# A two-layer graph network: edge features dotted in the backward pass, half of the layer norm input summed there, and a double-buffered middle stage

### What is the reference?

```python
def _typed_pass(feat, W, bias, src_idx, dst_idx, etypes, norm_per_edge, n):
    proj = jnp.einsum('ni,rio->rno', feat, W)
    m = proj[etypes, src_idx] + bias
    m = m * norm_per_edge[:, None]
    return segment_sum(m, dst_idx, num_segments=n)
...
m_forward = _typed_pass(feat, Wf, forward_bias, src, dst, etypes, norm_f, n)
m_backward = _typed_pass(feat, Wb, backward_bias, dst, src, etypes, norm_b, n)
s = feat @ loop_weight
s = s + s + self_bias
return s + m_forward + m_backward
...
z = h @ W.T
logits = z[src] @ a_src + z[dst] @ a_dst + e_feat @ a_e
e = jax.nn.leaky_relu(logits, ALPHA)
m = jax.ops.segment_max(e, dst, num_segments=N)
ex = jnp.exp(e - m[dst])
alpha = ex / jax.ops.segment_sum(ex, dst, num_segments=N)[dst]
return jax.ops.segment_sum(alpha[:, None] * z[src], dst, num_segments=N)
...
x = _layernorm(x + layer0(x, ...), axis=-1)
x = _layernorm(x + layer1(x, edge_attr_64, ...), axis=-1)
```

### What was edited?

The dot product of the edge features leaves the first stage. The backward pass now loads the features in 66 pieces of 25 edges per partition and dots two pieces in each of its first 33 laps (a lap is 18 groups), stores the results to a scratch table, gathers them in the order of the attention's groups, transposes them and copies them into the fourth word of the records there. The node tile's own x, its self loop and the forward sums and biases are summed into acc_f in the backward pass, one tile a lap; the backward pass keeps three PSUM banks for its sums in place of six. The middle stage keeps two buffers of its tiles and runs its steps one tile apart; clearing acc_b goes to GpSimd and keeping one column of z to ScalarE; its weights are loaded in the backward pass. In the forward pass's first lap the projection blocks start at the seventh group. If the edges were not sorted by destination, a second path on GpSimd would dot the features in the first stage; the inputs here do not take it.

```diff
...
+                v.up(dve.memset(rec_f[:, :, 3], 0.0))
                 settle()
                 dve.sem_inc(recs_made, 1)
-                dve.sem_inc(early_done, 1)
-
-                n = v.n
-                with dve.Fori(0, EDGE_STEPS) as step:
-                    for half in range(2):
-
-                        dve.wait_ge(feat_landed[half], step * 16 + 16)
-                        dve.tensor_tensor(feat[:, half, :, :], feat[:, half, :, :],
-                                          a_edge[:, :].unsqueeze(1).to_broadcast([EDGE_ROWS, CHUNK, ED]),
-                                          ALU.mult).then_inc(vdone, 1)
-                        dve.wait_ge(vdone, step * 2 + (n + half + 1))
-                        dve.tensor_reduce(rec_f[:, bass.ds(step * 2 * CHUNK + half * CHUNK, CHUNK), 3],
-                                          feat[:, half, :, :], AX.X, ALU.add).then_inc(feat_used, 1)
-                v.n += 2 * EDGE_STEPS
-                dve.wait_ge(feat_used, 2 * EDGE_STEPS)
-                dve.sem_inc(features_dotted, 1)
...
+                def block_at(m, first=False):
+
+                    if first and m < 12:
+                        return m - 6 if m >= 6 else None
                     return m // 2 if m % 2 and m < 4 * BLOCKS else None
...
-                ps_sum = psum("ps_sum_b", [P, RING, 512], behind)
+                ps_sum = psum("ps_sum_b", [P, SUM_BANKS, 512], behind)
+                ps_loop = psum("ps_loop", [P, 512], behind)[:, 0:D]
...
+                    def load_piece(step, half):
+                        sp.dma_start(feat[:, half, :, :], feat_rows[:, bass.ds(step * 2 * PIECE + half * PIECE, PIECE), :])\
+                            .then_inc(feat_loaded[half], 16)
...
+                    with sp.Fori(1, FEAT_LAPS) as step:
+                        for half in range(2):
+                            sp.wait_ge(reduced, step * 2 + (half - 1))
+                            load_piece(step, half)
+                        for k in range(2):
+                            load_turn(step * 2 + (k - 2))
...
+                    sp.wait_ge(reduced, PIECES)
+                    sp.dma_start(plain.ap()[0:E, :].rearrange("(p c) w -> p (c w)", c=EC), feature[:, :]).then_inc(plain_stored, 16)
...
+                    def load_x(t):
+                        if not isinstance(t, int) or t:
+                            act.wait_ge(looped, t)
+                            act.wait_ge(prepared, t * 4)
+                        act.dma_start(x_rows[:, :], x_pad[bass.ds(t * P, P), :]).then_inc(x_landed, 16)
+                        act.dma_start(x_cols[:, :, :], xT_pad[:, bass.ds(t * P, P)].rearrange("(k p) n -> p k n", p=P))\
+                            .then_inc(x_landed, 16)
...
+                    def prepare(t, k):
+                        here = acc_f[:, bass.ds(t * ROW, D)]
+
+                        if k == 0:
+                            dve.wait_ge(x_landed, t * 32 + 32)
+                            dve.nop(nofuse=True)
+                            dve.scalar_tensor_tensor(here, here, inv_f[:, bass.ds(t, 1)], x_rows[:, :], ALU.mult, ALU.add).then_inc(prepared, 1)
+                        elif k == 1:
+                            dve.wait_ge(looped, t + 1)
+                            dve.wait_ge(prepared, t * 4 + 1)
+                            dve.scalar_tensor_tensor(here, ps_loop, 2.0, here, ALU.mult, ALU.add).then_inc(prepared, 1)
+                        elif k == 2:
+                            dve.wait_ge(prepared, t * 4 + 2)
+                            dve.scalar_tensor_tensor(here, bias_f[:, :], some_f[:, bass.ds(t, 1)], here, ALU.mult, ALU.add).then_inc(prepared, 1)
+                        else:
+                            dve.wait_ge(prepared, t * 4 + 3)
+                            dve.tensor_tensor(here, here, bias_s[:, :], ALU.add).then_inc(prepared, 1)
+
+                    def dot(lap, half, part):
+                        if part == 0:
+                            dve.wait_ge(feat_loaded[half], lap * 16 + 16)
+                            dve.tensor_tensor(feat[:, half, :, :], feat[:, half, :, :],
+                                              a_edge[:, :].unsqueeze(1).to_broadcast([EDGE_ROWS, PIECE, ED]), ALU.mult).then_inc(multiplied, 1)
+                        else:
+                            dve.wait_ge(multiplied, lap * 2 + (half + 1))
+                            dve.tensor_reduce(feature[:, bass.ds(lap * 2 * PIECE + half * PIECE, PIECE)], feat[:, half, :, :],
+                                              AX.X, ALU.add).then_inc(reduced, 1)
+
+                    def one_lap(lap, late=False):
+                        fixed = isinstance(lap, int)
+                        for m in range(STRIP):
+                            match_group(lap * LAP + m // RING, m % RING)
+                            if m % RING:
+                                add(lap * LAP + m // RING, m % RING - 1)
+                            elif m or not fixed or lap:
+                                add(lap * LAP + (m // RING - 1), RING - 1)
+                            if m in (3, 5, 7, 9):
+                                prepare(lap, (m - 3) // 2)
+                            if m in (4, 6, 13, 15) and not late and (not fixed or lap < FEAT_LAPS):
+                                dot(lap, m // 9, m in (6, 15))
...
+                    def loop_product(t):
+
+                        pe.wait_ge(x_landed, t * 32 + 32)
+                        if not isinstance(t, int) or t:
+                            pe.wait_ge(prepared, t * 4)
+                        for k in range(KC):
+                            last = nc.tensor.matmul(ps_loop, x_cols[:, k, :], w_loop[:, k, :], start=(k == 0), stop=(k == KC - 1))
+                        last.then_inc(looped, 1)
...
+                        if q >= SUM_BANKS:
+                            pe.wait_ge(added[q - SUM_BANKS], turn + (turn0 + 2))
+                        else:
+                            pe.wait_ge(added[q - SUM_BANKS + RING], turn + (turn0 + 1))
...
+                    def clear(t, pair, buf):
+
+                        pool.wait_ge(vnorm, t * STEPS + (PRE + 1))
+                        pool.nop(nofuse=True)
+                        pool.tensor_copy(acc_b[:, bass.ds(t * ROW, NEG_MAX + 1)], fresh[:, :])
+
+                    in_pairs(pool, [(clear, 0)])
...
-                    in_pairs(pe, [(make_z, 2), (loop_product, 0)])
+                    in_pairs(pe, [(turn_x, 0), (make_z, 1)])
...
+                    def turn_back(t, pair, buf):
+                        if not isinstance(t, int) or t >= 2:
+                            act.wait_ge(z_summed, t - 1)
+                        act.wait_ge(x1_turned, t + 1)
+                        act.activation(x1T[:, buf, :, :], ps_t[:, buf, :, :], ACT.Copy).then_inc(x1T_made, 1)
+                        act.activation(acc_f[:, bass.ds(t * ROW, D)], x1[:, buf, :], ACT.Copy).then_inc(x1_kept, 1)
 
                     def copy_z(t, pair, buf):
-                        act.wait_ge(x1_turned, t + 1)
-                        act.activation(x1T[:, :, :], ps_t[:, :, :], ACT.Copy).then_inc(x1T_made, 1)
-                        act.activation(acc_f[:, bass.ds(t * ROW, D)], x1[:, :], ACT.Copy)
-
                         act.wait_ge(z_stored[buf], pair * 16 + 16)
                         act.wait_ge(z_summed, t + 1)
-                        act.activation(z_row[:, buf, 0:COUNT + 1], ps_z[:, 0:COUNT + 1], ACT.Copy).then_inc(z_made, 1)
-
-                    in_pairs(act, [(copy_z, 2), (make_std, 1)])
+                        act.wait_ge(vnorm, t * STEPS + (PRE + 1))
+                        act.activation(acc_b[:, bass.ds(t * ROW + S_DST, 1)], ps_z[:, buf, D + 1:D + 2], ACT.Copy)
+                        act.activation(z_row[:, buf, 0:COUNT + 1], ps_z[:, buf, 0:COUNT + 1], ACT.Copy).then_inc(z_made, 1)
+
+                    in_pairs(act, [(make_std, 0), (turn_back, 1), (copy_z, 2)])
...
                     def add_up(t, pair, buf):
 
                         at = in_register(dve, t * ROW)
                         rises = in_register(dve, t * STEPS + PRE)
-                        sums_b, sums_f = acc_b[:, bass.ds(at, D)], acc_f[:, bass.ds(at, D)]
 
                         def step(k):
 
                             dve.wait_ge(vnorm, rises + k)
 
-                        dve.wait_ge(x_landed[buf], pair * 32 + 32)
-                        if not isinstance(t, int) or t:
-
-                            dve.wait_ge(x1_made, t)
+                        if not isinstance(t, int) or t >= 2:
+
+                            dve.wait_ge(x1_made, t - 1)
                         step(0)
-                        dve.scalar_tensor_tensor(h[:, :], sums_f, inv[1][:, bass.ds(t, 1)], x_rows[:, buf, :], ALU.mult, ALU.add).then_inc(vnorm, 1)
+                        dve.scalar_tensor_tensor(h[:, buf, :], acc_b[:, bass.ds(at, D)], inv_b[:, bass.ds(t, 1)], acc_f[:, bass.ds(at, D)],
```

(172 more changed lines are left out.)

239 lines of the change are left out of this document (132 added, 107 removed).

### What did one profiled run look like?

How to read it: one execution, slowest core, us unless ns; L and a number is a source line. 1 busy time by engine, 2 the same in 40 slices (tenths; PEclk the granted TensorE clock), 3 DMA queues, 4 the chain that set the end, 5 groups by cost and what they waited for, 6 DMA issues and landing times. The chain is left out here.

```text
span 8463.8 us, 108954 instructions
## 1 busy us (share of the span) xinstructions
PE 5725.3 (68%) x19498; PEld 3596.6 (42%) x19498; DVE 4347.4 (51%) x12399; ACT 2420.4 (29%) x7310; POOL 5292.6 (63%) x5430
## 2 busy tenths in 40 slices
PE   7985267777777777666666766666566666666663
PEld 3432034444444444344444444434455455545542
DVE  8864455555543333333333333337566666666666
ACT  2321011111111111100000000012566666666663
POOL 0000067777777777577777777742777777777772
PEclk9987689999999999766666666657899999999996
DMA  4444434444444545544333333352333333333344
GB/s 158 153 174 187 163 128 136 139 136 136 139 145 152 157 152 146 112 111 111 106 105 105 105 104 105 105 85 71 95 102 102 101 101 101 102 101 103 100 99 64
DMA packets 409674, 1014.98 MB, mean 120 GB/s; under 512 B 160692, under 2 KB 207796, under 8 KB 381673
## 3 DMA queue, kind: packets, MB, share of 16 engines
q0 software_dynamic: 259936, 710.20, 32.0%
q1 hardware_dynamic: 113284, 186.77, 6.1%
q10 hardware_dynamic: 36416, 117.59, 3.8%
HBM read 789.92 MB, written 224.25 MB: 120 GB/s over the span
## 5 line engine op out<-in xcount | busy, mean ns | idle before, releaser
L1631 POOL DMA_INDIRECT gathered_z<-z_table,index x1824 | 1821.0, 998 | 593.0 <-issue 487.6
L1018 POOL DMA_INDIRECT gathered_f<-table_f,index x1716 | 1709.4, 996 | 568.7 <-issue 476.7
L1315 POOL DMA_INDIRECT gathered_b<-table_b,index x1716 | 1628.0, 949 | 573.8 <-issue 473.1
L1364 PE MATMUL ps_sum_b<-gathered_b,match_b 128*128 128x257 f32 x3432 | 1473.2, 581 | 711.4 <-DMA gathered_b<-table_b,index 496.3
L1364 PEld LDWEIGHTS ps_sum_b<-gathered_b,match_b 128*128 128x128 f32 x3432 | 885.4, 281 | 1299.4 <-DMA gathered_b<-table_b,index 843.7
L1200 PE MATMUL ps_sum_f<-gathered_f,match_f 128*128 128x257 f32 x3432 | 992.0, 419 | 596.0 <-DMA gathered_f<-table_f,index 562.8
L1769 PE MATMUL ps_o<-gathered_z,probT 128*128 128x258 f32 x3648 | 1070.3, 445 | 377.1 <-ACT probT L1671 377.1
L1345 DVE TENSOR_TENSOR acc_b<-acc_b,ps_sum_b 128x257 f32 x858 | 363.9, 424 | 1397.6 <-PE ps_sum_b L1364 1395.8
L1200 PEld LDWEIGHTS ps_sum_f<-gathered_f,match_f 128*128 128x128 f32 x3432 | 640.3, 201 | 1002.4 <-DMA gathered_f<-table_f,index 616.4
L1769 PEld LDWEIGHTS ps_o<-gathered_z,probT 128*128 128x128 f32 x3648 | 750.3, 216 | 590.3 <-issue 323.1
L1078 DVE TENSOR_TENSOR acc_f<-acc_f,ps_sum_f 128x257 f32 x858 | 363.7, 424 | 1239.3 <-PE ps_sum_f L1200 1216.4
(11 more groups left out here) (255 smaller groups left out, 6268.6 us busy)
## 6 DMA issues: line engine op xcount, KB each, us to landing
table_f<-acc_b ACTq DMA_DIRECT2D x98, 1024.0 KB, 4.3
table_b<-acc_b SPq DMA_DIRECT2D x98, 1024.0 KB, 4.4
feat<-in_edge_attr_dram SPq DMA_DIRECT2D x22, 2343.8 KB
gathered_z<-z_table,index POOLq DMA_INDIRECT x1824
gathered_f<-table_f,index POOLq DMA_INDIRECT x1716
gathered_b<-table_b,index POOLq DMA_INDIRECT x1716
slots_sb_a<-sorted_f SPq DMA_DIRECT2D x456, 8.0 KB
z_table<-z_row SPq DMA_DIRECT2D x49, 129.0 KB, 2.5
```

The lines of the kernel that those rows point to most:

```text
L1018: pool.indirect_dma_start(gathered[:, q, u, 0:D], None, rows_of_f, bass.IndirectOffsetOnAxis(ap=index[:, q, u:u + 1], axis=0)).then_inc(la ...
L1315: pool.indirect_dma_start(gathered[:, q, u, 0:D], None, rows_of_b, bass.IndirectOffsetOnAxis(ap=index[:, q, u:u + 1], axis=0)).then_inc(la ...
L1364: last = nc.tensor.matmul(ps_sum[:, q, 0:COUNT + 1], match[:, q, u, :], gathered[:, q, u, 0:COUNT + 1], start=(u == 0), stop=(u == GROUP_M ...
L1631: pool.indirect_dma_start(gathered[:, q, u, 0:DENOM + 1], None, z_table.ap(), bass.IndirectOffsetOnAxis(ap=index[:, q, u:u + 1], axis=0)). ...
```

### How long did it take before?

| what | us |
|---|---|
| time, median of three runs | 8434.29 |
| the profiled execution: its own time | 8465.49 |
| the profiled execution: its span | 8463.8 |
| TensorE busy | 5725.3 (68%) |
| GpSimd busy | 5292.6 (63%) |
| VectorE busy | 4347.4 (51%) |
| ScalarE busy | 2420.4 (29%) |
| mean DMA rate over the span | 120 GB/s |

### Faster or slower?

New time over old: 0.9527, so faster.

The changed kernel takes 8028.74 us (median of four runs, 8022.86 to 8052.57) where the kernel before takes 8431.91 us in the same comparison: a ratio of 0.9527, with a 95% interval of 0.9505 to 0.9548, 403 us less.

The account below looks back on a forecast made before the run. It took the projection to bound the first stage, TensorE the middle stage and gathers the backward pass. Its sum was 8434 - 340 - 124 + 20 = 7990 us, expected between 7925 and 8065.

Parts of the forecast that it names:

- the first stage: Start to first forward gather: without the dots the projection binds, gathers start near 760 us, not 1099, gaining about 340 us.
- The assumed pace of 14 us a tile: First stage after 540 us: about 14 of 49 projected tiles remain, some 195 us at the undisturbed pace.
- The loss to the later weight load: Forward pass: loading the backward table's weights later costs a few us of the 340 us gain.
- a charge of about 15 us: Backward pass: some 300 us of moved work fits beside the gathers; late matches, three banks, slow start cost 15 us.
- The middle stage: Between backward and attention gathers: a tile falls from 5.32 to 3.0 us, set by TensorE; 49 tiles give about 114 us.
- The weights loaded ahead: Middle stage: having its weights already loaded is worth some 10 us more.
- The feared loss: Backward pass: VectorE's in-order waits stop the gather ring in 33 feature laps, adding 500 us, giving 8475; slower 0.02.

### Why was the prediction right in its main step, and wrong on what the moved work costs?

**The main cause of the gain is the first stage, -328 us of -403.** The prediction said that the feature dots alone hold that stage after 540 us, that without them the projection would bind it, and that forward gathers would start near 760 us, 340 us earlier. They start at 771.6 us. With the features taken out of the kernel before, and nothing else changed, they start at 771.2 us and the whole kernel takes 8085.96 us in place of 8427.5. Before, VectorE had 227 us of work between 540 and 1036 us and waited for feature loads for 265; in the same stretch TensorE, busy for 225 us of 496, waited 168 us for its own loads of node columns, as the waits of the kernel before show (us in total, times, longest):

```profile
DVE feat L724 <- DMA feat<-in_edge_attr_dram: 265.1, 22, 23.9
PE ps_proj L757 <- DMA xT<-in_xT_pad_dram: 167.8, 13, 13.1
```

From 540 us on the changed kernel waits 3.7 us for those columns, and its projection ends at 748 us in place of 936. The assumed pace of 14 us a tile would have ended it at 735: TensorE is busy for 148 of the 160 us after 540, at a clock of 0.95. So the 12 us that were missed lie in the projection; the hand-over from its end to the first gather takes 23.5 us, and the predicted 760 left 25 for it.

**The loss to the later weight load did not come.** The prediction took off a few microseconds for the forward pass waiting for the backward weights. The forward pass took 2365.4 us after and 2371.2 before. Its gathers took 7.6 us less in all, and GpSimd's idle time between them grew by 1.9 us, so a loss is at most of that size.

**The backward pass is the step that failed: a charge of about 15 us was 79.** The prediction let the moved dots and sums fit beside the gathers at no cost of their own, and charged only for late matches (the one-hot matrices that TensorE waits for), the three PSUM banks and a slow start. None of those is what cost: GpSimd's idle time before the backward gathers went from 573.8 to 578.2 us only. The gathers themselves became longer, from a mean of 949 to 989 ns, 69.8 us in all, because each of the 66 feature multiplies holds up one gather, by 1.05 us. Both of the multiply's operands lie in SBUF; with the small one moved to PSUM, and the multiply as long as before, the mean was 949 ns again and the kernel took 7959.13 us, 70 us less than the changed kernel. VectorE's spare time was there, as predicted; the price was paid on the engine that paces the stage. (The 2202 us that the prediction gave the old pass count 40 us of idle time ahead of the first gather; from first to last gather it took 2160.7. No term of the sum rests on that.) The Trainium skill, "SBUF — State Buffer", section "Who interferes with whom", states that a VectorE instruction with two SBUF inputs contends with a GpSimd instruction that reads SBUF, and that a reduce never does; by that rule the multiply would be expected to hold the gathers and the reduce not, and the trace agrees: the gather inside a 1.82 us multiply took 2.50 us, the one inside a 1.81 us reduce 0.95. The same section also tells of a probe in which such a two-input operation did not stall a DMA issued by GpSimd; for the indirect gathers here the measurement says otherwise, and it decides.

**The middle stage gave 143 us where 124 were predicted, and not by the mechanism that was predicted.** The old tile of 5.32 us was read as a chain through VectorE, ScalarE and back. But from the first tile's first operation to the last's VectorE was at work for 205 of 263 us, and waited for ScalarE's square root for 7.5 us in all: it was held by its own operations and the short gaps between them. The new tile was put at 3.0 us, bound by TensorE, and takes 2.71 us, bound by VectorE: its six operations are 2.11 us and the gaps between them the rest. Of the 2.61 us between these two tiles, the operations that left VectorE are nearly all: the x, self-loop and two bias sums (0.49 + 0.42 + 0.48 + 0.42 us), the clearing of acc_b (0.27) and the two single columns (0.15 + 0.15), 2.38 us together by the durations in the trace before. The first of them is the x sum of 0.49 us; the timeline before has the others in the same tile:

```profile
5791.49 0.42 DVE L1534 SCALAR_TENSOR_TENSOR h<-ps_loop,h 128x256 f32<-128x256 f32 x1
5792.65 0.48 DVE L1537 SCALAR_TENSOR_TENSOR h<-bias_f,some_f,h 128x256 f32<-128x256 f32 x1
5793.16 0.42 DVE L1540 TENSOR_TENSOR h<-h,bias_s 128x256 f32<-128x256 f32 x1
5794.25 0.27 DVE L1547 TENSOR_SCALAR acc_b<-fresh 128x258 f32 x1
5794.43 0.15 DVE L1560 TENSOR_SCALAR acc_b<-ps_z 128x1 f32 x1
5794.50 0.15 DVE L1561 TENSOR_SCALAR acc_b<-fresh 128x1 f32 x1
```

That these operations make the gain is read from the two traces; no run moved them alone. What a run did show is that VectorE's order is not the gain: with each tile's layer norm finished before the next tile's sums, and all else as in the changed kernel, it is 168.8 in place of 164.9 us between the last backward and the first attention gather, and 8037.39 us in all, 9 us more and within the spread of the two. The other doubled buffers stayed in that run, so what they are worth to TensorE and ScalarE was not measured apart. The weights loaded ahead were put at 10 us; from the last backward gather to VectorE's first step of the stage it is 23.5 us after and 32.4 before, and to the first store of z 33.5 after and 40.1 before.

**The feared loss did not come.** The strongest way to a slower end was that VectorE's in-order waits would stop the gather ring in each feature lap. The backward gathers' waits for ScalarE's copies of their indices were 100.7 us before and 102.3 after. The terms as predicted sum to -444 us, as measured to -398; the 46 us between them are 64 in the backward pass and 12 in the first stage, less 19 in the middle stage and 11 in the forward pass. That the total of 7990 us came within 39 us of the measured 8028.74 is in part luck, as misses of 76 us one way and 30 us the other offset each other.

### What carries over to other kernels?

Work moved into the idle time of a second engine is free only if it leaves the pacing engine's own instructions as long as they were: after such a move, compare the pacing engine's mean duration, not just its idle time. Where GpSimd's gathers pace a stage, try giving long VectorE operations beside them one operand in PSUM; here one copy of 64 columns was worth 70 us. The chain that holds up a stage can also slow what runs beside it: here the projection ended at 936 us beside the feature loads and at 748 without them. So look at what binds next, and how fast it goes without the chain, before taking the whole distance as a gain.

### What did the runs show of the hardware?

The hold-up of a gather ends with the multiply: in all 66 cases, among them the gathers starting at 3603.18, 3628.50 and 3651.05 us, the gather ended 0.81 to 0.82 us after the multiply did, whether it had begun 0.05 or 1.29 us after the multiply's start, and it took 1.42 to 2.59 us. Each multiply met one, since a gather of 0.95 us begins every 1.25 us and a multiply lasts 1.82. The 61 gathers that lie wholly inside one of the reduces, which are as long, took 0.95 us at most. Adds of a PSUM and an SBUF operand, 858 of them in the pass, held up none in the kernel before, where the longest of 1716 gathers took 1.03 us.

The forward pass seems to pay the same price, and the change left it there. In the changed kernel its gathers take 992 ns on average beside a median of 946; 189 of the 1716 take more than 1.05 us, and 181 of these end 0.79 to 0.85 us after a VectorE operation with two operands in SBUF, the comparisons and products that make one-hot matrices for the sort. Together the 181 are 71 us above the median. No run gave those operations an operand in PSUM, so what of it can be had is open.

The same may explain why the attention, whose work the change leaves alone but for how its semaphores are counted, took 45 us less in the profile after: its gathers take 998 ns on average in the profile before and 971 after, while their medians are 947 and 946. In the profile before 187 of them take more than 1.05 us, and 186 of these end 0.8 us after the operation that reads raw twice from SBUF, as in this timeline of GpSimd and VectorE:

```profile
6533.84 1.45 POOL L1631 DMA_INDIRECT gathered_z<-z_table,index  x1 [0.30 <-issue]
...
6533.77 0.69 DVE L1706 SCALAR_TENSOR_TENSOR logit<-raw 128x512 f32<-128x512 f32 x1 [0.65 <-issue]
```

How many gathers meet that operation differs from profile to profile: 187 took more than 1.05 us in the one before, 98 in the kernel before without the feature dots, whose attention has the same instructions, and 88 in the changed kernel. That this sets the difference between executions was read from these traces and not tried in a run.

TensorE's matmuls waited 213.9 us for VectorE's matches in the backward pass before and 19.9 after; by the order of the code, the first match of a turn of six groups is now made ahead of the last add of the turn before, where it used to come behind it. Their waits for the gathers rose in exchange, from 496.3 to 711.1 us, and the pass became no shorter, as GpSimd paces it.
